# Last layer of a four-layer graph network: a new order of VectorE's and ScalarE's work around the row tiles

## What was changed

VectorE subtracts 1 from x after feature copy 2 instead of after copy 7, makes weight tile 0 after feature copy 4, feature copies 5 and 6 after that tile, and copy 7 after tile 1. It reads base products 0 to 3 after tiles 1, 2, 5 and 7 of head 0, instead of 1, 2, 3 and 4. In the later heads its elu comes after tile 2 instead of 1, and `add_rest` after tile 5 instead of 6. ScalarE scales the first two rows before it copies the adjacency product, takes the elu's exponential before row 3 instead of row 0, and scales the sums of the head before after row 7 instead of row 5. TensorE's list is the same, and so is all that is computed.

```diff
-            act.wait_ge(tile_used, W0)
-            freed(nc.scalar.activation(caT[:, :], U[2][:, :], ACT.Copy), "ca")
             for h in range(H3):
                 for j in range(T):
-                    if h >= 2 and j == 0:
+                    if (h, j) == (0, 2):
+                        act.wait_ge(tile_used, W0)
+                        freed(nc.scalar.activation(caT[:, :], U[2][:, :], ACT.Copy), "ca")
+                    if h >= 2 and j == 3:
                         elu_exp(h - 2)
                     scaled_rho(h, j)
-                    if h and j == 5:
-                        scaled_sums(h - 1)
+                if h:
+                    scaled_sums(h - 1)
...
-            for t in range(2, T):
+            features(2)
+            own(V.tensor_scalar(x[:, :, :], x[:, :, :], 1.0, None, ALU.subtract))
+            for t in range(3, 5):
                 features(t)
-            own(V.tensor_scalar(x[:, :, :], x[:, :, :], 1.0, None, ALU.subtract))
...
                     n = h * T + j
+                    if n == 1:
+                        features(5)
+                        features(6)
+                    if n == 2:
+                        features(7)
...
-                    if h == 0 and 1 <= j <= 4:
-                        base(j - 1)
-                    if h >= 2 and j == 1:
+                    if h == 0 and j in (1, 2, 5, 7):
+                        base((1, 2, 5, 7).index(j))
+                    if h >= 2 and j == 2:
                         elu(h - 2)
...
-                    if h and j == 6:
+                    if h and j == 5:
                         add_rest(h - 1)
```

## The computation

```python
def _L3_gnn_ref(inputs, adj, adj_seq, W, w1, b1, w2, b2, alpha, bias):
    bias_mat = -1000000000.0 * (1.0 - adj)
    coefs_adj = softmax(adj_seq, axis=-1)
    def head(Wh, w1h, b1h, w2h, b2h, ah, bh):
        fts = einsum('bnf,fo->bno', inputs, Wh)
        logits = (fts @ w1h + b1h)[:, :, None] + (fts @ w2h + b2h)[:, None, :]
        coefs_logits = softmax(leaky_relu(logits, 0.2) + bias_mat, axis=-1)
        coefs = ah * coefs_logits + (1.0 - ah) * coefs_adj
        vals = einsum('bnm,bmo->bno', coefs, fts) + bh
        return elu(vals + inputs)
    return mean(vmap(head)(W, w1, b1, w2, b2, alpha, bias), axis=0)
```

## The kernel as it stood

| | us |
|---|---|
| median of 3 runs | 333.31 (332.82 to 333.70) |
| the profiled execution | 332.75 |
| its span, slowest core (all cores 329.0 to 331.0) | 331.0 |
| TensorE busy | 290.8 (88%) |
| VectorE busy | 256.2 (77%) |
| ScalarE busy | 228.5 (69%) |
| first multiplication of a weight tile (L869), start | 256.7 |
| last one, start | 325.1 |
| one base product (L865) in the chain of waits | 1.73 |

### One profiled run, no edit

How to read it: one execution, slowest core, us unless ns; L and a number is a source line. 1 busy time by engine, 2 the same in 40 slices (tenths; PEclk the granted TensorE clock), 3 DMA queues, 4 the chain that set the end, 5 groups by cost and what they waited for, 6 DMA issues and landing times.

```text
span 331.0 us, 4421 instructions; the slowest of 8 cores (329.0 to 331.0 us)
## 1 busy us (share of the span) xinstructions
PE 290.8 (88%) x1638; PEld 166.4 (50%) x1638; DVE 256.2 (77%) x419; ACT 228.5 (69%) x276; POOL 108.6 (33%) x60
## 2 busy tenths in 40 slices
PE   5898999898999899887787877879999959999993
PEld 5354855753443345611111111147544839999993
DVE  2329777857899999999999999956335758797986
ACT  1847886237998885688888888856687516778742
POOL 2698300200000000457798779952910000000000
PEclk9799999999999999999999999999999996999999
DMA  6999300003899200000000000000014000000001
GB/s 189 320 332 342 113 1 2 0 1 140 146 128 128 30 4 0 5 0 0 2 1 0 0 3 0 1 0 2 0 67 190 0 0 2 2 1 2 1 2 63
DMA packets 6730, 18.37 MB, mean 56 GB/s; under 512 B 786, under 2 KB 1202, under 8 KB 6706
## 3 DMA queue, kind: packets, MB, share of 16 engines
q1 hardware_dynamic: 6708, 18.09, 21.0%
HBM read 15.95 MB, written 2.13 MB: 55 GB/s over the span
## 4 chain that ended last, share of the span: by engine, by line
PE 37%; DVE 35%; issue 10%; DMA 6%; ACT 5%; SPq 4%; POOL 2%; DVEq 1%; POOLq 0%
PE U L753 9%; PE U L622 9%; DVE ring L1054 7%; DVE ring L1106 6%; PE U L869 6%; DVE U L1060 6%; DMA adjN<-adj_rows 6%; PE U L818 4%; DVE ring L1196 3%; PE U L824 2%; PE U L865 2%; SPq L341 2%; ACT adjN L587 2%; SPq L339 2%; POOL stat L390 2%
## 5 line engine op out<-in xcount | busy, mean ns | idle before, releaser
L1106 DVE SCALAR_TENSOR_TENSOR ring<-pm,col,U 128x1024 f32<-128x1024 f32 x64 | 77.7, 1276 | 3.6 <-PE U L622 3.6
L525 ACT ACTIVATE ring<-ring 128x1024 f32<-128x1024 f32 x64 | 67.7, 1058 | 14.1 <-DVE ring L1106 7.9
L869 PE MATMUL U<-stacks,ring 128*128 128x129 f32 x512 | 61.2, 284 | 4.2 <-DVE ring L1196 4.2
L869 PEld LDWEIGHTS U<-stacks,ring 128*128 128x128 f32 x512 | 60.7, 200 | 6.4 <-DVE ring L1196 5.4
L404 POOL TENSOR_SCALAR m<-adjT 128x1024 f32<-128x1024 f32 x8 | 29.1, 3632 | 69.7 <-DVE mneg L1070 68.5
L622 PE MATMUL U<-stacks 97*128 97x512 bf16 x128 | 37.5, 384 | 14.7 <-DVE ring L1106 14.0
L452 ACT ACTIVATE ring<-U 128x1024 bf16<-128x1024 f32 x48 | 45.4, 1029 | 6.3 <-DVE mx L1052 3.5
L737 PE MATMUL U<-adjN,misc 128*128 128x512 bf16 x128 | 35.8, 379 | 2.6 <-DVE mx L1060 2.6
L753 PE MATMUL U<-ring,va 128*32 128x512 f32 x256 | 33.9, 604 | 1.5 <-ACT ring L525 1.5
L639 PE MATMUL U<-adjT,hN 128*128 128x512 f32 x64 | 31.9, 623 | 3.4 <-ACT hN L447 3.4
L622 PEld LDWEIGHTS U<-stacks 97*128 97x128 bf16 x128 | 7.3, 97 | 53.1 <-DVE ring L1106 51.1
(11 more groups left out here) (165 smaller groups left out, 394.0 us busy)
## 6 DMA issues: line engine op xcount, KB each, us to landing
adjT<-adj_cols SPq DMA_DIRECT2D x8, 512.0 KB, 10.8
adjN<-adj_rows SPq DMA_DIRECT2D x8, 512.0 KB, 17.8
stacks<-scratch_qk_parts SPq DMA_DIRECT2D x12, 256.0 KB, 12.7
scratch_qk_parts<-misc SPq DMA_DIRECT2D x2, 768.0 KB, 4.8
misc<-scratch_rho SPq DMA_DIRECT2D x3, 512.0 KB, 4.2
late_sb<-late SPq DMA_DIRECT2D x1, 906.0 KB, 19.2
xin<-x_tiles SPq DMA_DIRECT2D x2, 256.0 KB, 3.4
ring<-w_rows SPq DMA_DIRECT2D x1, 512.0 KB, 19.4
```

The source lines that it names most:

```text
L525: nc.scalar.activation(ring[:, n % RING, :], ring[:, n % RING, :], ACT.Exp).then_inc(weights, 1)
L869: return pe.matmul(acc_of(h, t), ring[:, j, t * P:(t + 1) * P], vals[:, j, h, :], start=(j == 0 and t in (0, 3, 6)), stop=(j == T - 1), sk ...
L1106: ins = V.scalar_tensor_tensor(ring[:, n % RING, :], pm[:, bass.ds(sign[h] + (j % 2) * 2 * N, N)], wabs[:, h:h + 1], u[:, :], ALU.mult, AL ...
```

## Timing with the edit

Change in run time: -1.7%.

The kernel took 327.76 us after the change (327.53 to 328.87, 4 runs) and 333.50 us before it (332.82 to 333.89, 4 runs). The ratio is 0.9833, with a 95% interval of 0.9815 to 0.9851: faster by 1.7%, or 5.7 us. The profiled execution took 327.53 us, with a span of 325.8 us on core 3, the slowest; all cores lie between 323.0 and 325.8 (before 329.0 to 331.0).

What follows compares the result with a forecast made beforehand. TensorE and VectorE were taken to bound the kernel in turn: 6.8 us from head 0, at most 1 us from later heads, less losses, taken as 7 us. Forecast 326.3 us, range 324.2 to 329.8.

Steps and rivals of the forecast that it cites:

- The end of head 0: Head 0 on TensorE: first tile at 257.3, plus 14.1 for tiles and 2 x 1.73 for two products, ends at 274.9.
- the late start: TensorE's first weight tile in head 0: starts 0.6 us later, as feature copy 7 lands behind base product 0.
- The 6.8 us by which head 0 was to end earlier: Head 0 on TensorE: ends 6.8 us earlier than 281.65, by filled idle time and a held clock.
- this and other losses: Whole kernel: other cores' clock fell less, spans up to 2 us shorter, and some waits left out; hence 7 us.
- idle time filled and the clock held: Head 0 on TensorE: no 2.69 us idle, no granted clock of 0.50 after it; together 6.8 us.
- The later heads: VectorE per later head: some 14.2 us instead of 15.4, about TensorE's 14.1; carries head 0's gain, plus at most 1 us.
- the strongest way to the other side: Later heads: VectorE waits at `add_rest` for ScalarE, 18 us per head, kernel about 335 us; slower given 0.04.
- The early weight tile: Head 0: VectorE makes tile 0 in idle time, done near 251.4 instead of 256; TensorE's first tile starts 0.6 us later.

## Afterwards

### Why the prediction was right, and which term was too large

**The main cause.** In head 0 VectorE read base product 3 before it made tile 5, and TensorE issues that product only behind tile 4: each waited for the other in turn. The timeline of VectorE, core 7 of the kernel before, shows its half, the wait for that product and tile 5 made behind it:

```profile
270.40 1.41 DVE L1161 SCALAR_TENSOR_TENSOR pm<-U,stat,pm 128x512 f32<-128x512 f32 x2 [3.86 <-PE U L865]
271.73 1.28 DVE L1196 SCALAR_TENSOR_TENSOR ring<-stacks,td,adjT 128x1024 f32<-128x1024 f32 x1
```

Reading base products 2 and 3 two and three tiles later takes both of TensorE's waits for tiles away (0.91 and 2.69 us). Made alone in the kernel before, this move took the stretch from TensorE's first base product to the end of the span from 76.1 to 76.4 us on seven of eight cores down to 71.2 to 71.5; put back in the kernel after, it took it from 70.3 to between 74.4 and 76.2. So by itself it gives 5.0 of the whole change's 6.0 us in this stretch (medians of the cores).

**The end of head 0.** The prediction had it at 274.9, 21.5 us after the first base product. On core 3 after the change it was 21.8 after it (255.51): the last three tiles began at 271.96, and their 48 matmuls take 5.36 us (46.91 x 48 / 420), which gives 277.3. The mechanism and the sum of eight tiles and two products held to 0.3 us, as did the late start to 0.2 us: TensorE's first tile began 3.8 us after the first product where it had been 3.4, behind a wait of 0.38 us for feature copy 7.

**The step that was mis-sized.** The 6.8 us by which head 0 was to end earlier were read on core 7, where the clock had fallen longest. On that core the three tiles behind the long wait took 8.59 us before. The chains of waits of cores 1 and 0 of the kernel before show what the others had (start, us, what):

```profile
273.18 7.28 PE U L869 x48
...
295.93 0.31 DVE r L1168 x3
```

```profile
273.48 27.08 PE U L869 x240
```

Five more cores had 7.1 to 7.3 us for the 48 matmuls, and on core 0 the clock did not fall: 240 in 27.08 us are 5.4 for 48. On core 1 head 0 ended 27.0 us after the first product (280.48 less 253.50), so the gain there was 27.0 - 21.8 = 5.2 us. The prediction took off only 0.8 us for this and other losses, from 6.8 and at most 1 to 7.

**What the clock was worth.** The prediction put the gain down to idle time filled and the clock held. The second half is weak. With TensorE's 2.7 us wait filled by 12 unused matmuls in the kernel before, the clock held in head 0 on all cores and the stretch was still 76.0 to 76.2 us on six of them, and 77.6 and 77.7 on two whose clock fell later, in the last head: VectorE, ready for its first reciprocal hardly sooner, set the pace of the heads behind, and TensorE waited some 2.0 us for the last tile. Core 0 of the kernel before, whose clock did not fall, shows the same without any edit; the timeline of TensorE there:

```profile
318.65 5.62 PE L869 MATMUL U<-stacks,ring 128*128 128x129 f32 x48 [2.03 <-DVE ring L1196]
```

It waited 2.03 us for the last tile, the other cores 0.62 to 0.66. Only where TensorE sets the pace does a fall cost its full time: with the reads put back in the kernel after, a core whose clock fell for long took 76.2 us and one where it hardly fell 74.4 (the first 420 of TensorE's last 432 matmuls took 48.8 and 47.2 us). So in that kernel the late reads are worth 4.1 us where the clock hardly fell (74.4 less 70.3), 3.6 of them the two waits, and up to 1.8 us more where it fell. The Trainium skill, "TensorE: Matmul & The Clock Gate", section "What's actually happening", says that the gate passes either all of the 2.4 GHz clock or half of it, by how busy the engine has been. This case agrees as to the levels: the granted clock was 0.50, 1.2 GHz, between 274 and 278 us on core 7 behind the 2.69 us wait, and 1.00 on core 3 of the kernel after, which has no such wait.

**The later heads.** The prediction had VectorE at 14.2 us per head instead of 15.4, and up to 1 us from it. From the first reciprocals of one head to those of the next it took 14.1 (278.11, 292.19 and 306.25 on core 3). From the end of head 0 to the last reciprocal the time went from 44.6 us on core 1 (280.48 to 325.08) to 43.7 (277.3 to 321.04), 0.9 us. Its only wait in a head is 0.69 us, at `add_rest`. These moves are what lets the early end of head 0 arrive: without them the stretch was 71.9 to 72.2 us, with them alone 75.3 to 75.6. So the strongest way to the other side, `add_rest` held up by ScalarE until a head takes 18 us, did not happen.

**The early weight tile.** The prediction let weight tile 0, made before feature copies 5 to 7, start TensorE's tiles 0.6 us later, and counted on it for tiles in stock. The cost came; the gain did not. With all copies and the subtraction first and all else as changed, the stretch was 69.6 to 69.9 us against 70.3, and the whole times 326.68 and 327.26 against 327.53 to 328.87. With the old lists in the later heads it is the same: 71.2 to 71.5 us with the late reads alone, 71.9 to 72.2 with the early tile and ScalarE's early rows added. Where VectorE is ahead by that tile it only waits longer for the base products (0.88, 1.34 and 1.49 us on core 3, against one wait of 0.87 with the copies first), while copy 7, which frees head 0's PSUM unit, comes later. That ScalarE's copy of the adjacency product now comes behind two scaled rows was not tried by itself; with the copies first, TensorE waited 0.57 and 0.34 us on two cores for that copy ahead of its first base product, which the stretch does not count.

**From 6.0 to 5.7.** On the median of the cores the stretch fell by 6.0 us, but the first base product began 0.5 us later in the profile after (254.15 against 253.65, the medians of eight cores). ScalarE's copy of the rows that go out to HBM (rho), ahead of it, before any of the moved work can matter, was already late by as much (median 242.8 against 242.35), and from there to the first base product it is 11.15 us on all cores before and on seven of eight after (11.29 on the eighth), so this is scatter of the layers before. 7 us were forecast, 5.7 came, and 327.76 lies within 324.2 to 329.8.

### What to carry to other kernels

Where an engine reads a product between two pieces of its own supply, count behind which of those pieces the producer issues it. Here base product 3 is issued behind tile 4: read right behind VectorE's tile 4 it made both engines wait in turn, read behind tile 7 it did not hold TensorE up. How late is late enough was not tried. Take the price of a clock fall from more than one core, and ask whether the engine whose clock fell is the one that sets the pace behind it. A piece made early was worth nothing here, where nobody waited for it, and it ties whatever now stands behind it to its own inputs.

### What the runs showed of the hardware

The same wait does not bring the same clock. Ahead of the last 48 matmuls of head 0 TensorE had waited 2.69 or 2.70 us on every core of the kernel before; one core stayed at full clock (5.4 us for the 48), six took 7.1 to 7.3 us and one 8.59. In the kernel with that wait filled by unused matmuls, 36 of the last 48 matmuls of the last head, behind a wait of some 2 us, took 4.30 us on core 3 and 5.94 on cores 0 and 5.

The early weight tile made TensorE depend on a DMA. Its scaled row needs a row vector that is stored to HBM and read back; when this lands late, VectorE's tile 0 is late, feature copy 5 behind it too, and TensorE stops ahead of the base products. The chain of waits of core 6 in the kernel with the moves in head 0 alone (start, us, what):

```profile
242.68 2.55 DMA scratch_rho<-mrow
245.23 0.02 issue
245.25 6.24 DMA misc<-scratch_rho
...
251.57 1.16 ACT stacks L574
...
252.82 0.98 DVE ring L1203
...
254.03 0.69 DVE stacks L1134
254.72 0.04 issue
254.76 1.12 PE U L825 x2
```

The read of 512 KB took 6.24 us there, and 4.16 on core 5 of the kernel after. TensorE's idle time ahead of its last features was 2.11 us on core 6 of the first of these, 0.59 on another of the same execution and 0.68 on one core of the kernel after with the late reads put back; no core of the kernel before had it. From the copy of rho to the first base product it was 13.3 us on that core 6 instead of 11.15, ahead of the stretch and not counted in it. The Trainium skill, "DMA: Bandwidth & Descriptors", section "Latency and other measured facts", speaks of a fixed cost of about 2 us per DMA, most of it the receipt round trip to the memory written. The 16 KB store ahead of the read took 2.55 us, which is near it.
